# MLP tails of a graph network: parametric ReLU on ScalarE from PSUM, the last bias added on VectorE, turns written out

### What is the reference?

```python
def _mlp(x, W1, b1, W2, b2, W3, b3):
    a = jax.nn.leaky_relu
    x = a(x @ W1 + b1, NEG_SLOPE)
    x = a(x @ W2 + b2, NEG_SLOPE)
    return a(x @ W3 + b3, NEG_SLOPE)
u, v = (u_node_feats, v_node_feats)
for _ in range(NUM_ROUNDS):
    v = _mlp(uv_adj_mat @ u, uv_W1, uv_b1, ...)
    u = _mlp(vu_adj_mat @ v, vu_W1, vu_b1, ...)
return v
...
x = _layernorm(x + _L0_gnn_ref(x, ..., adj, adj, ...))   # the MLP network
x = _layernorm(x + _L1_gnn_ref(x, adj, W, b))            # D^-1/2 (A+I) D^-1/2 x W^T + b
x = _layernorm(x + _L2_gnn_ref(x, adj, W, b))            # relu(... (x W) + b)
x = _layernorm(x + _L3_gnn_ref(x, adj))                  # adj^T x / column sums
```

### What does the change do?

In the MLP tails, ScalarE reads `dense` from PSUM and applies bias and leaky ReLU in one instruction (Prelu, alpha 0.01) into `act_t`; the VectorE instructions for `leaky1` and `leaky2` are gone. The third bias is no longer put into `natural` by a matmul of 64 rows; VectorE adds it while it reads `natural` into `pre_t`, where ScalarE copied before. ScalarE then makes `u_hi` by Prelu from `pre_t`, while VectorE makes `act_n` from it. `b_last` is loaded for all 128 partitions. `run_turns` and GpSimd's loop are written out in full, without hardware loops.

```diff
-def run_turns(eng, body):
+def run_turns(body):
     for group in GROUPS:
-        split = KINDS[group.sweep] in LONG_TAILS
-        at_end = group is GROUPS[-1]
-        start = (int(split) if group.second else 1 + split)
-        for i in range(start):
-            body(turn_of(group, i))
-        with eng.Fori(start, HALF - 1 if at_end else HALF) as i:
-            body(turn_of(group, i))
-        if at_end:
-            body(turn_of(group, HALF - 1, last=True))
+        for i in range(HALF):
+            body(turn_of(group, i, last=group is GROUPS[-1] and i == HALF - 1))
...
-                with pool.Fori(0, BLOCKS) as i:
+                for i in range(BLOCKS):
...
                     act.wait_ge(dense_done[k], e + 1)
-                    nc.scalar.activation(pre_t[:], dense[k % 2][:], ACT.Identity,
-                                         bias=b_mlp[:, bias:bias + 1]).then_inc(pre_ready[k], 1)
-                elif step == "leaky3":
-                    act.wait_ge(natural_done, e + 1)
-                    nc.scalar.activation(pre_t[:], natural[:], ACT.Copy).then_inc(pre_ready[2], 1)
+                    nc.scalar.activation(act_t[:], dense[k][:], ACT.Prelu, bias=b_mlp[:, bias:bias + 1],
+                                         alpha=LEAK).then_inc(act_ready[k], 1)
...
                     if kind == MLP_U:
-                        act.wait_ge(act_ready[2], e + 1)
-                        source = act_n[:]
...
+                        act.wait_ge(pre_ready, e + 1)
+                        nc.scalar.activation(target[:, cols(tail.out)], pre_t[:], ACT.Prelu,
+                                             alpha=LEAK).then_inc(u_hi_ready, 1)
+                        return
...
-                if step in ("leaky1", "leaky2"):
-                    k = int(step[-1]) - 1
-                    dve.wait_ge(pre_ready[k], e + 1)
-                    nc.vector.scalar_tensor_tensor(act_t[:], pre_t[:], LEAK, pre_t[:], ALU.mult,
-                                                   ALU.max).then_inc(act_ready[k], 1)
-                elif step == "leaky3":
-                    dve.wait_ge(pre_ready[2], e + 1)
+                if step == "leaky3":
+
+                    dve.wait_ge(natural_done, e + 1)
+                    mlp = tail.sweep % 2
+                    nc.vector.tensor_tensor(pre_t[:], natural[:], b_last[:, mlp * BLOCK:(mlp + 1) * BLOCK],
+                                            ALU.add).then_inc(pre_ready, 1)
+
+                    dve.wait_ge(pre_ready, e + 1)
                     nc.vector.scalar_tensor_tensor(act_n[:], pre_t[:], LEAK, pre_t[:], ALU.mult,
                                                    ALU.max).then_inc(act_ready[2], 1)
...
                         mlp = tail.sweep % 2
-                        nc.tensor.matmul(natural[:], ident_r[0:ROWS, P:2 * P], b_last[:, mlp * BLOCK:(mlp + 1) * BLOCK],
-                                         start=True, stop=False)
                         pe.wait_ge(act_ready[1], e + 1)
                         for c in range(TILES):
                             done = nc.tensor.matmul(natural[:, tile(c)], act_t[:, tile(c)], w[:, mlp * 3 + 2, :],
-                                                    start=False, stop=c == TILES - 1)
+                                                    start=True, stop=True)
```

More of the change, by code:

```diff
@@ L41 @@
 ADJ = ADJ_T + BLOCKS * BLOCKS
-ROWS, LO_ROW = 64, 32
 LN_EPS = 1e-5
@@ L273, in gnn_stack @@
         b_mlp = sb("b_mlp", [P, 4])
-        b_last = sb("b_last", [ROWS, 2 * BLOCK], f32r)
+        b_last = sb("b_last", [P, 2 * BLOCK])
         b_conv = sb("b_conv", [P, TILES + 1, FEATURES])
-        ident = sb("ident", [P, 2 * P])
-        ident_r = sb("ident_r", [P, 2 * P], f32r)
+        ident = sb("ident", [P, P])
+        ident_r = sb("ident_r", [P, P], f32r)
         ones = sb("ones", [P, 1])
@@ L290, in gnn_stack @@
         constants_loaded = sem("constants_loaded")
-        constants_hi = sem("constants_hi")
         constants_ready = sem("constants_ready")
@@ L303, in gnn_stack @@
         dense_done = [sem(f"dense_done{k}") for k in range(2)]
-        pre_ready = [sem(f"pre_ready{k}") for k in range(3)]
+        pre_ready = sem("pre_ready")
         act_ready = [sem(f"act_ready{k}") for k in range(3)]
@@ L383, in turn_loads @@
                       .then_inc(raw_loaded[slot], 16)
-            run_turns(sp, turn_loads)
+            run_turns(turn_loads)
         @block.gpsimd
@@ L484, in tail_step @@
                     if kind == MLP_U:
-                        act.wait_ge(act_ready[2], e + 1)
-                        source = act_n[:]
[L487 to L491, removed]
+                        act.wait_ge(pre_ready, e + 1)
+                        nc.scalar.activation(target[:, cols(tail.out)], pre_t[:], ACT.Prelu,
+                                             alpha=LEAK).then_inc(u_hi_ready, 1)
+                        return
+                    act.wait_ge(normed, norm_tail + 1)
+                    if kind == CONV_2:
+                        nc.scalar.activation(target[:, cols(tail.out)], normed_n[:],
+                                             ACT.Copy).then_inc(u_hi_ready, 1)
                         return
@@ L502, in load_constants @@
                 act.dma_start(ident[:], constants).then_inc(constants_loaded, 16)
-                act.dma_start(partial[0:ROWS, 0:2 * BLOCK], last_biases.partition_broadcast(ROWS))\
+                act.dma_start(b_last[:], last_biases.partition_broadcast(P))\
                    .then_inc(constants_loaded, 16)
@@ L510, in split_turn @@
             def split_turn(turn):
-                order = ("scale_out", "scale_in", "leaky1", "leaky2", "leaky3", "root", "operand")
+                order = ("scale_out", "scale_in", "leaky1", "leaky2", "root", "operand")
                 for k in range(LEAD, turn.granules + LEAD + 1):
@@ L531, in split_turn @@
                         act.wait_ge(constants_loaded, CONSTANTS)
-                        nc.scalar.activation(ident_r[:], ident[:], ACT.Copy)
-                        nc.scalar.activation(b_last[:], partial[0:ROWS, 0:2 * BLOCK],
-                                             ACT.Copy).then_inc(constants_hi, 1)
+                        nc.scalar.activation(ident_r[:], ident[:], ACT.Copy).then_inc(constants_ready, 1)
                     if k < turn.granules + (0 if turn.last else LEAD):
@@ L564, in _ @@
             nc.scalar.activation(root[:], x_res[:, 0:TILES], ACT.Copy).then_inc(part_free, 2)
-            run_turns(act, split_turn)
+            run_turns(split_turn)
             finale, = turn_of(GROUPS[-1], HALF).tails
@@ L684, in tail_step @@
                     high, low = u_hi[there], u_lo[there]
+                    if kind == MLP_U:
+                        dve.wait_ge(act_ready[2], e + 1)
                     if kind in (MLP_U, CONV_2):
@@ L738, in split_turn @@
             def split_turn(turn):
-                order = ("leaky1", "leaky2", "leaky3", "sum", "moments", "norm", "normalise", "operand")
+                order = ("leaky3", "sum", "moments", "norm", "normalise", "operand")
                 counts = {tail.stage: [0] for tail in turn.tails}
@@ L745, in split_turn @@
                         split_x(k // GRANULES_PER_BLOCK)
[L746 to L750, removed]
                     if k < turn.granules + (0 if turn.last else LEAD):
@@ L779, in _ @@
             nc.vector.memset(newton[:], 0.0).then_inc(evacuated, 1)
-            run_turns(dve, split_turn)
+            run_turns(split_turn)
             finale, = turn_of(GROUPS[-1], HALF).tails
@@ L911, in products @@
                         sum_degrees()
-            run_turns(pe, products)
+            run_turns(products)
             tail_step(turn_of(GROUPS[-1], HALF).tails[0], "natural")
@@ L925 @@
     strip = (-1, P, TILES * BLOCK)
-    two_rows = np.zeros((P, P), np.float32)
-    two_rows[[0, LO_ROW]] = 1
     arrays = {
@@ L941 @@
         "conv_biases": np.stack([np.asarray(L1_gnn_b), np.asarray(L2_gnn_b)]),
-        "constants": np.concatenate([np.eye(P, dtype=np.float32), two_rows], axis=1),
+        "constants": np.eye(P, dtype=np.float32),
     }
```

### Where does the old version spend its time?

One profiled execution on the slowest core, in us unless ns is written; L12 is line 12 of the kernel. 1 busy time (PEld: TensorE's weight loads), 2 busy tenths in 40 slices (PEclk: granted clock), 3 DMA queues, 4 the chain that ended last, 5 costly groups with the idle time before them and its releaser, 6 DMA issues.

```text
span 1661.3 us, 24076 instructions
## 1 busy us (share of the span) xinstructions
PE 1602.0 (96%) x7016; PEld 1266.0 (76%) x7016; DVE 1422.3 (86%) x2052; ACT 1071.8 (65%) x1622; POOL 125.2 (8%) x63
## 2 busy tenths in 40 slices
PE   6999999999999999999999999988999999999997
PEld 4778777787877788778878688866888767777775
DVE  6888888988889888898886987779777899999997
ACT  6776666756676666766664656556555667766774
POOL 0000000000000000000000201003001124320111
PEclk9999999999999999999998999999999999999999
DMA  9886667766677666776665766657676779889995
GB/s 357 330 332 232 246 227 263 277 244 227 231 274 275 232 227 251 279 257 227 249 228 198 257 233 224 241 212 253 253 249 232 258 275 348 316 327 360 363 374 209
DMA packets 62973, 442.23 MB, mean 266 GB/s; under 512 B 7184, under 2 KB 7952, under 8 KB 9680
## 3 DMA queue, kind: packets, MB, share of 16 engines
q1 hardware_dynamic: 61056, 438.33, 71.9%
q0 software_dynamic: 640, 2.10, 0.3%
q10 hardware_dynamic: 1232, 1.25, 0.3%
HBM read 439.55 MB, written 2.10 MB: 266 GB/s over the span
## 4 chain that ended last, share of the span: by engine, by line
PE 74%; DVE 14%; issue 7%; DMA 2%; ACT 2%; DVEq 1%; ACTq 0%; SPq 0%; POOL 0%; POOLq 0%
PE acc L866 17%; PE acc L868 16%; PE acc L867 16%; DVE mat_lo L579 7%; PE part L866 5%; PE part L868 5%; PE part L867 5%; PE dense L798 4%; PE natural L815 2%; DMA raw<-stream 2%; DVE normed_n L677 1%; ACT mat_hi L436 1%; DVE stats L650 1%; PE natural L811 1%; DVE sum_n L633 1%
## 5 line engine op out<-in xcount | busy, mean ns | idle before, releaser
L579 DVE TENSOR_TENSOR mat_lo<-raw,mat_hi 128x1024 fp32r<-128x1024 f32 x832 | 1000.0, 1228 | 175.4 <-ACT mat_hi L436 150.9
L436 ACT ACTIVATE mat_hi<-raw 128x1024 fp32r<-128x1024 f32 x704 | 732.0, 1056 | 238.4 <-PE acc L868 108.6
L866 PE MATMUL acc<-mat_hi,u_hi 128*128 128x512 f32 x1664 | 698.7, 420 | 38.8 <-DVE mat_lo L579 31.7
L868 PE MATMUL acc<-mat_hi,u_lo 128*128 128x512 f32 x1664 | 653.4, 393 | 0.0
L867 PE MATMUL acc<-mat_lo,u_hi 128*128 128x512 f32 x1664 | 652.2, 392 | 0.0
L866 PEld LDWEIGHTS acc<-mat_hi,u_hi 128*128 128x128 f32 x1664 | 314.8, 189 | 144.2 <-DVE mat_lo L579 47.7
L867 PEld LDWEIGHTS acc<-mat_lo,u_hi 128*128 128x128 f32 x1664 | 315.3, 189 | 76.9 <-issue 18.7
L868 PEld LDWEIGHTS acc<-mat_hi,u_lo 128*128 128x128 f32 x1664 | 314.3, 189 | 68.1
L443 ACT ACTIVATE mat_hi<-raw 128x512 fp32r<-128x512 f32 x256 | 159.1, 624 | 102.5 <-PE part L868 91.4
L591 DVE TENSOR_TENSOR row_sums<-row_sums,raw 128x512 f32 x256 | 176.3, 689 | 4.4
L412 POOL COPY x_res<-normed_n 128x512 f32 x24 | 80.6, 3360 | 1186.3 <-DVE normed_n L677 1186.3
(11 more groups left out here) (87 smaller groups left out, 687.5 us busy)
## 6 DMA issues: line engine op xcount, KB each, us to landing
raw<-stream SPq DMA_DIRECT2D x416, 1024.0 KB, 4.8
x_res<-stream SPq DMA_DIRECT2D x8, 256.0 KB, 11.0
out_blocks<-normed_n POOLq DMA_DIRECT2D x8, 256.0 KB, 2.8
w<-weights ACTq DMA_DIRECT2D x1, 512.0 KB, 8.5
b_conv<-conv_biases ACTq DMA_DIRECT2D x5, 64.0 KB, 16.5
partial<-last_biases ACTq DMA_DIRECT2D x1, 256.0 KB, 11.8
ident<-constants ACTq DMA_DIRECT2D x1, 128.0 KB, 11.0
b_mlp<-mlp_biases ACTq DMA_DIRECT2D x1, 2.0 KB, 6.5
```

The costliest lines, as they stand in the source:

```text
L436: nc.scalar.activation(mat_hi[:, k % SPLIT_SLOTS, :], raw[:, slot, start:start + GRANULE], ACT.Copy).then_inc(hi_done, 1)
L579: nc.vector.tensor_tensor(mat_lo[:, k % SPLIT_SLOTS, :], raw[:, slot, start:start + GRANULE], mat_hi[:, k % SPLIT_SLOTS, :].bitcast(f32), ...
L866: nc.tensor.matmul(target, u_hi[parity][:, tile(jt)], hi, start=start, stop=False)
L868: done = nc.tensor.matmul(target, u_lo[parity][:, tile(jt)], hi, start=False, stop=stop)
```

### What were the times without the change?

| what | value |
|---|---|
| time, median of 3 (lowest to highest) | 1664.64 us (1663.4 to 1666.46) |
| span of the profiled execution | 1661.3 us |
| busy PE / VectorE / ScalarE | 1602.0 / 1422.3 / 1071.8 us (96 / 86 / 65%) |
| bias matmul L811 | x40, 20.1 us busy, 502 ns each |
| third-layer matmuls L815 | x320, 46.3 us busy, 288 ns each |
| ScalarE dense to `pre_t` L460, natural to `pre_t` L464 | x80, 684 ns; x40, 598 ns |
| VectorE `act_n` L616 | x40, 687 ns |
| ScalarE activation table loads | 2, 1283 ns each |
| instruction queues q8 and q14 | 45 packets, 0.55 MB |
| `raw` transfers | x416, 1024 KB each, median 4.8 us from issue to landing |

### What was expected?

The prediction took TensorE to bound the MLP sweeps: 16.3 us from 32 tails without the bias matmul plus 2.8 us from VectorE gave 19 us, 1664.6 - 19 = 1645.5 us, range 1633 to 1657.

### Faster or slower?

Faster: a run takes 1.4% less time than it did.

The kernel after takes 1641.14 us (median; 1639.55 to 1641.75) against 1664.6 us (1663.4 to 1666.46): a ratio of 0.9864 with a 95% interval of 0.9852 to 0.9875, or 23.5 us less. On a second chip the same two kernels gave 0.9857 (0.9838 to 0.9877).

What follows compares the result with a forecast made beforehand.

Steps and rivals of the forecast that it cites:

- TensorE sets the pace in the MLP sweeps: MLP sweeps, 300 to 360 us: TensorE busy all 60.00 us, VectorE 53.16, ScalarE 39.63; what counts is what leaves TensorE.
- 0.51 us saved for each tail: MLP tails: last product to first third-layer matmul falls from 0.74 to 0.23 us; 32 of 40 tails give 16.3 us.
- Nothing for the four tails of the first group: First four MLP tails: no saving counted, as DMA is 93% busy at 348 GB/s and PE only 82.85 of 100 us.
- 2.8 us from VectorE's net relief: Four tails about 900 to 960 us, where VectorE leads: two 688 ns activations less, one add more, 0.69 us net each.
- Nothing for the written-out turns: Loop turns written out: no saving counted, since TensorE shows no gap where loops turn.
- The way to the other side: Instruction queues: twice the 45 packets, each holding up TensorE or VectorE by 1 us, cost 45 us, 1690 us; slower 0.11.
- ScalarE's lighter work and the tail's shorter chain lie off the path: MLP tails: dropping the 598 ns natural copy and shortening the layer chain gain nothing, since TensorE hardly waits for a tail.

### Why the prediction held, and where its sum was off

The main cause of the measured 23.5 us is the bias matmul that left TensorE. With that matmul taken out of the kernel before and nothing else changed (the third bias is then missing from the result), the time was 1640.6 us against 1663.4, ratio 0.9868 (0.9838 to 0.9897), the same within the interval as the 0.9864 of the whole change; with it put back into the kernel after, the time was 1658.1 us.

- **TensorE sets the pace in the MLP sweeps, so only what leaves TensorE counts.** This was right, and it was the step that mattered. With the first two leaky ReLUs in two steps again VectorE carried 46 us more, and the kernel stayed at 1642.6 us. With the matmul out alone the saving from tail to tail is 0.59 to 0.66 us in 33 of the 39 steps; it is nothing at the three starts of a sweep from tail 8 to 9, 16 to 17 and 24 to 25.
- **0.51 us saved for each tail by taking the bias matmul out.** This term was mis-sized: it is 0.63 us by the timeline of one tail, and 0.64 from tail to tail in most turns. The prediction took the distance from the last product to the first third-layer matmul (0.74 to 0.23 us, exactly as forecast) and stopped there. The third-layer matmuls themselves became shorter too: from the first of them to the next product it was 0.92 us behind the bias matmul and 0.80 without it. The cost of an instruction on a pipelined engine is read from the last neighbour ahead to the first one behind that the change leaves alone.
- **Nothing for the four tails of the first group, since DMA is 93% busy and TensorE only 82.85 of the first 100 us.** This was wrong. From tail 1 to 2, 2 to 3 and 3 to 4 the kernel after gained 0.64 us each. These tails lie between 53 and 138 us, and in the stretch from 45 to 145 us of the trace before TensorE is busy 100.00 of 100.00 us, in its first 55 us with DMA at 92%; what was missing in the first 100 us was missing in the first 45, at the start. The average hid two stretches with different limits.
- **2.8 us from VectorE's net relief (two activations less, one add more) in the four tails where it leads.** The direction was right, the size too large. That VectorE leads in this group, from about 900 to 960 us, is borne out: taking only the matmul out gained nothing from its first tail to the third (18.31, 18.33, 18.32 us ahead of before), while TensorE's waits for `act_t`, VectorE's second activation, rose from 2.5 to 3.5 us over the whole run. From its first tail to its fourth the group took 50.15 us before, 50.06 with the turns written out alone and 49.42 with the lighter tail and the bias matmul in place: 0.6 us for the lighter tail. That kernel had gained 2.05 us by the third tail and gave 1.32 back ahead of the fourth, and why is not settled. With the whole change the group took 48.77 us, and with the two leaky ReLUs on VectorE again 51.32.
- **Nothing for the written-out turns.** Too low: written out alone they gave 0.9974 (0.9959 to 0.9988), 4.0 us. Whether they add to the matmul's gain is not shown, since 0.9853 with both and 0.9868 with the matmul alone overlap. In the one profile with the turns written out alone TensorE is 0.4 us ahead at the first tail, gains 0.1 us more with each sweep and 1.1 us in the degree computation; the rest of its 3.6 us lies behind the MLP sweeps. The 1.1 us goes with the granted clock (0.83 there, 0.78 before), and two profiles of the kernel after differ by as much in that stretch, so it can't be put down to the turns. Which wait gave the rest is not settled: the share of the chain that no event explains fell from 7 to 1%, far more than the quarter of a per cent of time gained.
- **The way to the other side: twice as many instruction packets, each holding up an engine by 1 us, 1690 us.** The packets did double, 92 for 45, and the kernel with the turns written out alone became faster, not slower, so the fetch costs nothing visible. The page "Runtime: NRT & Kernel Launch" of the Trainium skill, section "Instruction fetch mechanics", says that straight code is prefetched while a taken branch out of the prefetched window stalls. The direction agrees; no row here shows one such stall by itself.
- **ScalarE's lighter work and the tail's shorter chain lie off the path.** Right as far as the times show: with the matmul out and the turns written out, the old tail took 1639.0 us and the new one 1638.9 us on the same chip. A small cost came with the new tail that the prediction did not have: the add on VectorE, 684 ns, makes `mat_lo` late in six turns, 0.3 to 0.4 us of TensorE each, 1.9 us together, visible in the trace though not in the medians.

That the forecast of 19 us came as near to 23.5 as it did was in part luck. Terms that were too low (0.12 us in most tails, the first group, the written-out turns) were partly offset by savings that did not arrive: from tail 1 to tail 32 the kernel after gained 15.35 us, where 31 steps of 0.64 us would be 19.8. With the matmul out alone it was 17.6 us, since nothing was gained where a sweep begins; of the other 2.2 us, 1.9 are the six late turns. Nor did the prediction have the granted clock, which was 0.92 in the first 45 us of the kernel after and 0.96 in a second profile of it, against 1.00 before; the kernel after was 0.2 us behind at its first tail in both, though with the two leaky ReLUs in two steps again, at 1.00, it was 1.5 us ahead. Why its clock fell there is not settled.

### What carries over to other kernels?

On an engine that is busy in every microsecond of a stage, price an instruction by the distance between the two neighbours that stay, not by its own slot. Moving work from that engine to another that is itself 85% busy paid here, and cost 0.3 us in the turns where the new instruction stood in a burst; look at the place in the queue where it stands, not at the mean load alone. Before a stretch is called bound by something else, cut it where its limits change: here 45 us of start made the next 55 us look bound by DMA. Before a microsecond in one stretch is put down to an edit, compare the granted clock of that stretch in both traces, and two profiles of one kernel.

### What did the runs show of the hardware?

- A matmul of 64 rows between two kinds of 128-row matmuls cost 0.63 us, though product matmuls of the same 512 columns start 0.23 us apart: 0.08 us of extra distance ahead of it (0.31 for 0.23), 0.43 to the next, and 0.12 in the eight matmuls that accumulate onto it. Whether the 64 rows, the change of type or the accumulation makes the extra was not tried.
- Prelu with a bias took ScalarE 684 ns for 128x512 from PSUM, as Identity did, and the kernel after has the same two activation table loads, the last at 876.7 us ahead of the first Sqrt, though Prelu alternates with Sqrt from there on. The page "ScalarE: Activation LUTs" of the Trainium skill, section "Step-by-step: what each stage is for", says that the rate is the same for all functions; the rows agree.
- TensorE's clock fell while TensorE was busy. In the degree computation before, 64 matmuls of one column run back to back; the granted clock is 0.62 in that stretch and 0.50, the 1.2 GHz level, in the next, where products start 0.43 us apart, and then 0.99 again. The matmuls, and stretches, before (columns as above):

```profile
877.76 11.04 PE L835 MATMUL degree_sums<-ones,row_sums 128*128 128x1 f32 x64
```
```profile
877.90:888.80 10.90, 10.90 (x66) 10.90 (x64) 2.46 (x3) 1.26 (x2) 0.00 (x0) 0.62 0.35 129
888.80:894.10 5.30, 5.30 (x13) 4.14 (x14) 1.23 (x1) 2.34 (x2) 0.00 (x0) 0.50 0.00 0
894.10:900.00 5.90, 5.90 (x25) 4.41 (x24) 5.23 (x15) 3.26 (x5) 0.00 (x0) 0.99 0.50 178
```
